# Two-layer attention and convolution block: value sums over eight key tiles at a time, and a third score bank

**Profile.** One profiled execution on the slowest core, in us unless ns is written; L12 is line 12 of the kernel. 1 busy time (PEld: TensorE's weight loads), 2 busy tenths in 40 slices (PEclk: granted clock), 3 DMA queues, 4 the chain that ended last, 5 costly groups with the idle time before them and its releaser, 6 DMA issues. The chain is left out here.

```text
span 2865.3 us, 47980 instructions
## 1 busy us (share of the span) xinstructions
PE 2671.6 (93%) x12668; PEld 1497.5 (52%) x12668; DVE 1923.4 (67%) x3021; ACT 1920.5 (67%) x3324; POOL 407.4 (14%) x1356
## 2 busy tenths in 40 slices
PE   6999899998999988999889998999999999999978
PEld 3454465544655456554565545655456554555536
DVE  5786486755777467784767846787376873777725
ACT  3577656785577855777557775577755777567755
POOL 0022100221012200122001220012200222002220
PEclk8899999999999999999999999999999999999989
DMA  3000311012100021001210011100211002110001
GB/s 97 23 26 15 85 37 32 26 31 69 48 27 21 29 74 44 26 23 43 58 45 26 26 53 49 46 21 25 73 35 42 26 18 76 32 42 27 22 6 44
DMA packets 140966, 112.31 MB, mean 39 GB/s; under 512 B 9546, under 2 KB 135466, under 8 KB 140810
## 3 DMA queue, kind: packets, MB, share of 16 engines
q1 hardware_dynamic: 140810, 110.35, 13.4%
HBM read 51.60 MB, written 25.17 MB: 27 GB/s over the span
## 5 line engine op out<-in xcount | busy, mean ns | idle before, releaser
L573 DVE TENSOR_REDUCE MP<-PS 128x1 f32<-128x1024 f32 (+1 forms) x1024 | 1219.1, 1220 | 439.7 <-PE PS L851 439.6
L459 ACT ACTIVATE PE_<-PS 128x512 f32<-128x512 f32 x2048 | 1107.4, 596 | 384.6 <-PE PS L932 377.0
L932 PE MATMUL PS<-QA,KA 128*128 (+1 forms) x2048 | 733.4, 439 | 24.1 <-ACT PE_ L459 17.2
L851 PE MATMUL PS<-KA,QC 128*128 128x512 f32 (+1 forms) x2048 | 671.3, 434 | 15.4 <-issue 12.6
L932 PEld LDWEIGHTS PS<-QA,KA 128*128 128x128 f32 x2048 | 349.2, 190 | 566.4 <-ACT PE_ L459 489.8
L904 PE MATMUL PS<-PE_,V 128*32 128x512 f32 x4096 | 547.3, 606 | 0.2
L851 PEld LDWEIGHTS PS<-KA,QC 128*128 128x128 f32 x2048 | 385.2, 196 | 127.8 <-issue 44.8
L1027 PE MATMUL PS<-XNT,W 96*128 (+1 forms) x768 | 362.9, 625 | 19.8 <-issue 19.8
L328 POOL TENSOR_TENSOR TMP<-ST 128x4 f32<-128x4 f32 x192 | 36.1, 205 | 2042.3 <-DVE ST L607 2042.3
L1056 PE MATMUL PS<-W,T 128*128 128x192 f32 x1536 | 284.0, 339 | 39.3 <-DVE X L738 26.9
L1056 PEld LDWEIGHTS PS<-W,T 128*128 128x128 f32 x1536 | 265.3, 198 | 63.2 <-ACT T L498 55.1
(11 more groups left out here) (89 smaller groups left out, 1662.8 us busy)
## 6 DMA issues: line engine op xcount, KB each, us to landing
XL<-in_x SPq DMA_DIRECT2D x64, 384.0 KB, 3.6
XR<-in_x SPq DMA_DIRECT2D x64, 384.0 KB, 3.3
out_x<-X SPq DMA_DIRECT2D x64, 384.0 KB, 2.6
QC<-QA SPq DMA_DIRECT2D x208, 64.0 KB, 1.8
QA<-QA SPq DMA_DIRECT2D x64, 128.0 KB, 2.4
KA<-KA SPq DMA_DIRECT2D x64, 128.0 KB, 2.4
QC<-QA SPq DMA_DIRECT2D x8, 384.0 KB, 2.9
W<-in_fc SPq DMA_DIRECT2D x2, 288.0 KB
```

Of the source, the lines that this page charges most:

```text
L459: nc.scalar.activation(PE_[:, t % PS_SLOTS, :], PS[:, score_bank(j, t), :], ACT.Exp).then_inc(exp_done, 1)
L573: nc.vector.tensor_reduce(where, PS[:, bank:bank + 2, :], AX.XY, ALU.max).then_inc(max_done, 1)
L851: ins = nc.tensor.matmul(PS[:, bank + h, :], QC[:, slot * P:(slot + 1) * P], keys, start=True, stop=True)
L932: nc.tensor.matmul(PS[:, score_bank(j, t), :], KA[:, t * P:(t + 1) * P], QA[:, bass.ds(j * CH, CH)], start=True, stop=True).then_inc(s2_do ...
```

**Starting point.**

| what | value |
|---|---|
| median of three runs | 2871.74 us (2870.63 to 2872.43) |
| the profiled execution: its own time, its span | 2867.23 us, 2865.3 us |
| granted TensorE clock, mean over the span | 0.961 |
| busy: TensorE, VectorE, ScalarE, GpSimd | 93%, 67%, 67%, 14% |
| exponentials (L459) | 2048, 1107.4 us busy |
| score products (L932), maxima products (L851) | 2048 each, 733.4 and 671.3 us busy |
| value sums (L904) | 4096 instructions, 547.3 us busy |
| reductions of the maxima (L573) | 1024, 1219.1 us busy |
| last group of one image (copies of its sums start at 979.73 and 1000.93) | 21.20 us apart |

**Task.**

```python
def layer0(x):                       # x: 8 images of 64x64 tokens, 192 channels, float32
    q, k, v = x @ w_q, x @ w_k, x @ w_v          # 24 channels each
    beta = softmax(q @ k.T)                      # 4096 x 4096 per image
    return gamma * (beta @ v) @ w_o + x

def layer1(x):
    xn = layer_norm(x) * norm_w + norm_b
    d = argmax(selector(mean |gradients of xn.mean(-1)|))   # one scan direction per image
    h = gelu(conv3(scan(xn, d) @ fc1_w + fc1_b))
    return x + unscan(h @ fc2_w + fc2_b)

out = layer1(layer0(x))
```

**Patch.** Eight key tiles make one set of value sums, formed right behind the scores of the same eight tiles; before, four tiles made one set, a quad later. The scores take three banks in the order 4, 5, 7 within each eight tiles, and bank 7 is lent to the residual products and transposes at the end of each eight. In each pair of score products the maxima product comes first. The output projections of group j - 1 stand at the ends of the first two octets of group j, and the transposes of group j - 2 at the ends of the last two (in the last group those of j - 2 and j - 1 both stand between its scores). VectorE does the residual additions behind the fourth and the eighth reduction of a group, and ScalarE copies the sums at the group's start and normalises at its end. The core of the diff:

```diff
-WARM = 4
+OCT = 8
-NQ = NT // WARM
-PS_SLOTS = 8
+NQ = NT // OCT
+PS_SLOTS = OCT
+RING = (4, 5, 7)
@@ score_bank
-            return (4, 5, 0, 1)[t % 4] if isinstance(j, int) and j == NCH - 1 else 4 + t % 2
+            return (4, 5, 0, 1)[t % 4] if isinstance(j, int) and j == NCH - 1 else RING[t % OCT % 3]
@@ ScalarE
-            def attend(b, j, with_max, with_out):
+            def attend(b, j, with_out, with_turned):
+                last = isinstance(j, int) and j == NCH - 1
+                if with_out:
+                    copy_sums(b, j - 1)
                 for t in range(NT):
-                    if t % WARM == 0:
-                        act.wait_ge(pv_done, b * (NCH * NQ) + j * NQ + (t // WARM + 1))
+                    if t % OCT == 0:
+                        act.wait_ge(pv_done, b * (NCH * NQ) + j * NQ + (t // OCT + 2))
                     act.wait_ge(s2_done, b * (NCH * NT) + j * NT + (t + 1))
                     nc.scalar.activation(PE_[:, t % PS_SLOTS, :], PS[:, score_bank(j, t), :], ACT.Exp).then_inc(exp_done, 1)
+                    if with_turned:
+                        if t == (3 if last else 3 * OCT - 1):
+                            if not last:
+                                act.wait_ge(xnt_done, b * (2 * NCH) + j * 2 - 1)
+                                maximum_row(j + 1, PS[HC:HC + 1, 7, :])
+                            copy_xnt(b, j - 2, 0)
+                        if t == (OCT - 1 if last else NT - 1):
+                            copy_xnt(b, j - 2, 1)
+                    elif t == 3 * OCT - 1:
+                        act.wait_ge(mrow_done, b * 3 + j + 2)
+                        maximum_row(j + 1, PS[0:1, 7, :])
                     if with_out:
-                        if t == 3:
-                            copy_sums(b, j - 1)
-                        if t in (19, 21, 23, 25):
-                            normalise(b, j - 1, (t - 19) // 2)
-                        if t == 27 and with_max:
-                            maximum_row(b, j + 1)
-                        if t in (27, 31):
-                            copy_xnt(b, j - 1, 0 if t == 27 else 1)
+                        if t == (3 * OCT - 1 if last else NT - 1):
+                            for u in range(TC):
+                                normalise(b, j - 1, u)
+                    if last and t in (NT - 5, NT - 1):
+                        copy_xnt(b, j - 1, 0 if t == NT - 5 else 1)
@@ VectorE
+                maxima(0, 4)
+                if with_out:
+                    add_layer0(b, j - 1, 0)
+                    token_statistics(b, j - 1, 0)
+                maxima(4, 8)
+                if units:
+                    join_max(b, j + 1, j * (4 * QT) + (AHEAD + 2 * QT))
+                    dve.wait_ge(nm_ready, b * NCH + j + 2)
+                if with_out:
+                    add_layer0(b, j - 1, 1)
+                    token_statistics(b, j - 1, 1)
+                maxima(8, 4 * QT)
@@ TensorE
+            def sums(b, j, q):
...
+                for g in range(OCT):
+                    t = OCT * q + g
+                    e = g % 4
+                    if e == 0:
+                        pe.wait_ge(exp_done, b * (NCH * NT) + j * NT + (t + 4 + 2))
+                    ins = nc.tensor.matmul(PS[e * G:(e + 1) * G, 6, :], V[:, t, :], PE_[:, t % PS_SLOTS, :],
+                                           start=(q == 0 and g < 4), stop=(q == NQ - 1 and g >= 4))
                 ins.then_inc(pv_done, 1)
...
+                for p in range(NT // 2):
+                    maxima(p)
+                    scores(2 * p)
+                    scores(2 * p + 1)
+                    if last:
+                        if p in (1, 3):
+                            transpose_xn(b, j - 2, p // 2)
+                        if p in (4, 6):
+                            output_projection(b, j - 1, p // 2 - 2, j * 2 - 2)
+                        if p in (13, 15):
+                            transpose_xn(b, j - 1, (p - 13) // 2)
+                    if p % 4 == 3:
+                        q = p // 4
+                        if not last:
+                            if (with_out and q < 2) or q == 2 or with_turned:
+                                pe.wait_ge(exp_done, b * (NCH * NT) + j * NT + (OCT * q + OCT))
+                                carry(pe)
+                            if with_out and q < 2:
+                                output_projection(b, j - 1, q, None)
+                            if with_turned and q == 2:
+                                pe.wait_ge(nm_ready, b * NCH + j + 2)
+                                carry(pe)
+                                transpose_xn(b, j - 2, 0, HC + 1)
+                            elif with_turned and q == 3:
+                                transpose_xn(b, j - 2, 1)
+                            elif q == 2:
+                                maximum_row(b, j + 1, 7)
+                        sums(b, j, q)
```

More of the change, by code:

```diff
@@ L193, in score_bank @@
         def score_bank(j, t):
-            return (4, 5, 0, 1)[t % 4] if isinstance(j, int) and j == NCH - 1 else 4 + t % 2
-        def row_bank(j):
-            return 3 if isinstance(j, int) and j == 0 else 7
+            return (4, 5, 0, 1)[t % 4] if isinstance(j, int) and j == NCH - 1 else RING[t % OCT % 3]
         def hidden_bank(m):
@@ L297, in _ @@
                 prepare(b + 1)
-                with sp.Fori(0, NCH - 2) as c:
+                with sp.Fori(0, NCH - 3) as c:
                     store(b, c)
                 first_window(b + 1)
-                store(b, NCH - 2)
-                store(b, NCH - 1)
+                for c in range(NCH - 3, NCH):
+                    store(b, c)
             attention(B - 1)
@@ L440, in turn, with maximum_row @@
                     copy_xnt(b, NCH - 1, 1)
[L442 to L451, removed]
-            def attend(b, j, with_max, with_out):
+            def maximum_row(j, source):
+                nc.scalar.activation(QA[0:1, bass.ds(j * CH, CH)], source, ACT.Copy).then_inc(qm_ready, 1)
@@ L459, in attend @@
                     nc.scalar.activation(PE_[:, t % PS_SLOTS, :], PS[:, score_bank(j, t), :], ACT.Exp).then_inc(exp_done, 1)
-                    if with_out:
-                        if t == 3:
-                            copy_sums(b, j - 1)
-                        if t in (19, 21, 23, 25):
-                            normalise(b, j - 1, (t - 19) // 2)
-                        if t == 27 and with_max:
-                            maximum_row(b, j + 1)
-                        if t in (27, 31):
-                            copy_xnt(b, j - 1, 0 if t == 27 else 1)
-                    elif t == 17:
-                        maximum_row(b, j + 1)
@@ L472, in attention @@
-            def attention(b):
-                maximum_row(b, 0)
-                attend(b, 0, True, False)
-                with act.Fori(1, NCH - 1) as j:
+                    if with_turned:
[9 more added lines that the diff above has]
+                        maximum_row(j + 1, PS[0:1, 7, :])
@@ new lines, in attend @@
+                    if with_out:
+                        if t == (3 * OCT - 1 if last else NT - 1):
[3 more added lines that the diff above has]
+                        copy_xnt(b, j - 1, 0 if t == NT - 5 else 1)
+            def attention(b):
+                act.wait_ge(mrow_done, b * 3 + 1)
+                maximum_row(0, PS[0:1, 3, :])
+                attend(b, 0, False, False)
+                attend(b, 1, True, False)
+                with act.Fori(2, NCH - 1) as j:
@@ L476, in attention @@
                     attend(b, j, True, True)
-                attend(b, NCH - 1, False, True)
+                attend(b, NCH - 1, True, True)
             def hidden_chunk(b, c, s):
@@ L611, in attend, with maxima @@
             def attend(b, j, units, with_out):
-                for u in range(max(units, 1)):
-                    if u < units:
+                def maxima(first, last):
+                    for u in range(first, min(last, units)):
                         take_max(b, j * (4 * QT) + (AHEAD + u), (u // QT + FIRST) % 4, u % QT, 2 * (u % 2))
[L616 to L628, removed]
+                maxima(0, 4)
[10 more added lines that the diff above has]
+                maxima(8, 4 * QT)
             def attention(b):
@@ L858, in scores_ahead, with output_projection @@
                                    1 if isinstance(quarter, int) and quarter == 0 else 2)
[L860 to L866, removed]
+            def output_projection(b, j, h, turned):
                 if h == 0:
                     pe.wait_ge(pvs_ready, b * NCH + j + 2)
-                    pe.wait_ge(xnt_a, b * (2 * NCH) + j * 2)
+                    if turned is not None:
+                        pe.wait_ge(xnt_a, b * (2 * NCH) + turned)
                 pe.wait_ge(x1_ready, b * (2 * NCH) + j * 2 + (h + 2))
@@ L882, in transpose_xn @@
                     pe.wait_ge(x1_ready, b * (2 * NCH) + j * 2 + 4)
-                    if rows > HC:
```

(56 more changed lines are left out.)

**After the run.** The edit cost 1.6% of the run time.

| | before | after |
|---|---|---|
| median | 2871.38 us (2870.63 to 2872.43) | 2916.52 us (2914.67 to 2919.36) |
| ratio, 95% interval | | 1.0158 [1.014, 1.0175] |
| span of the profiled execution | 2865.3 us | 2917.4 us |
| attention of the third image, from the copy of its first maxima to the copy of its last sums | 218.11 us | 225.73 us |

A forecast was written before the change was run, and what follows sets the result against it. The prediction took each octet to be bound by a serial chain through VectorE's reductions, about 6.7 us; per image -2.2 + 1.1 + 3.1 = +2.0 us, over eight images 16 us, giving 2886 us, range 2832 to 2940.

The forecast's parts named there:

- its sum of 2.0 us per image: Attention, per image: -2.2 for groups 0 and 1, +1.1 for groups 2 to 6, +3.1 for the last group.
- a serial chain now ties each octet: All eight PE_ slots belong to one octet, so its exponentials wait for the previous octet's sums; before, four slots stayed ahead.
- The saving of switches: TensorE's value sums: two sets in a row 1.85 instead of 2.00 us; with the scores' switch roughly 0.3 per eight tiles.
- the switch of the scores: TensorE, before the second set of sums: this switch goes too, within roughly 0.3 us saved per eight tiles.
- Which chain ends an octet: Octet end: VectorE's two 1.22 us reductions before the fourth maxima product give about 6.7 us, 6.95 with residual additions; ScalarE 6.6.
- the 6.45 us that the forecast held possible without that wait: Octets with residual work, fourth maxima product never waiting for VectorE: groups 1 to 6 gain 1 us each; faster, chance 0.33.
- Groups 2 to 6: Four octets give 27.3 us, bunched ScalarE work at group's end adds about 0.3: 27.6, 0.2 to 0.3 over before.
- Groups 0 and 1: First two query groups: less residual work, so they gain about 1.6 and 0.6 us.
- The last group: No maxima products to fill the waits: about 24.3 us against 21.2 before, 3.1 worse.

**Why the time rose by 45 us, and where the prediction was right and wrong.**

The forecast was 2886 us, 0.5% slower (its sum of 2.0 us per image makes 2888); measured were 2916.5 us, 1.6% slower. That a serial chain now ties each octet (a set of eight key tiles) held: eight exponentials, the residual work, the sums and the next octet's first score follow one another, and ScalarE stands still in between. Which engine ends that chain, and how long it is, did not hold. That the direction came out right was in part luck, since an error of the other sign stood in for the missing time (the last group, below).

The main cause of the rise is the order in the pairs. The change puts a maxima product ahead of the first two scores of each octet, on that chain: 1.00 us from the end of the sums to the next exponential, and 0.53 where the scores come first, so the maxima product is about 0.46 us of it. With the two scores put ahead again in every pair, and all else of the change kept, the kernel took 2862.7 us instead of 2916.5: 54 us less, and 9 less than before the change (0.9969 [0.9957, 0.998]). With that order the rest of the change, value sums over eight tiles included, is therefore a small gain; which of its parts bring it was not tried. The order counts as a whole: with the scores ahead in the first pair of each octet only, the kernel took 2999.8 us, in the other three pairs only 2912.7.

A second part of the rise stands in the waits: up to three waits behind the one for an octet's sixth exponential are passed one by one after it ends. With those of the transposes moved ahead of it the kernel took 2890.4 us, 26 less. The two were not tried together, so their sum isn't known. By place, over the eight images, groups 3 to 5 make 30 of the 51 us, group 0 and the start ahead of its first exponential 13, groups 2 and 6 5 each; groups 1 and 7 give 2 back.

Point by point:

- **The saving of switches** was forecast as sixteen matmuls in 1.85 us instead of twice 1.00. The trace shows 926.23 to 928.08: 1.85. The Trainium skill ("TensorEngine Tiling (Array Packing)", Key Properties) says that changing the tiling mode drains TensorE. By that rule, with sums that use 32 columns of the array between products that use 128, fewer changes save time; the trace agrees, with 0.15 us per eight tiles. The forecast's other 0.15 us, for the switch of the scores, no run shows apart.
- **Which chain ends an octet** was the step that failed first. The forecast took VectorE's (the fourth maxima product behind two reductions), 6.7 us or 6.95 with residual additions, over ScalarE's, which it put at 6.6 without giving terms. ScalarE's is the longer one: 7.23, 7.10, 7.36 and 6.94 us in the four octets of group 4. In it the sums take the forecast's 1.85 us. The residual product takes 0.85 us until the sums start, where the forecast had 0.55 for that work (0.57 to 0.61 held for the transposes). The rest takes 4.40 to 4.89 us, where 6.6 leaves 4.2: 3.05 to 3.13 for six exponentials, 0.28 to 0.76 from the sixth to the residual work, 1.00 to 1.08 from the end of the sums to the next exponential. With VectorE's reductions halved the kernel gained 29 us, and the octets of groups 4 and 5 lost only 0.06 to 0.13 us each: VectorE did not end them, it only slowed the exponentials (3.05 us for six instead of 3.12), and the 6.45 us that the forecast held possible without that wait did not come (7.02 in the second octet). The two chains lie close, though: with the scores ahead in every pair, the second octet of group 4 falls by only 0.28 us of the 0.46, as the fourth maxima product's wait for VectorE then comes last; halving the reductions there too brings 34 us more.
- **Groups 2 to 6** were to lose 0.2 to 0.3 us each. Groups 3 to 5 lost 1.30 to 1.37, group 2 lost 0.59 and group 6 nothing in the third image. (In the fifth to seventh image group 6 lost 1.65; there the granted clock fell, to a mean of 0.57 over the 3.9 us from 1702.50 in the fifth.) Group 2 has the same work as 3 to 5 but is written out, while those are in a loop with a counter in a register: from the sixth exponential to the residual product its second octet takes 0.14 us, theirs 0.28. That the counts of the waits are worked out there is the likely reason; it was not tried.
- **Groups 0 and 1** were to gain 1.6 and 0.6. Group 1 gained 0.11. Group 0 lost 2.40 in the third image, 1.98 of it in its first octet and 0.42 in the other three. That image is the worst: over the eight, group 0 lost 0.95 on average (in the fourth it gained 0.39), and the start ahead of its first exponential grew by 0.70, which the scores put ahead in every pair took back (3.82 us before, 4.53 after, 3.84 with that order). The forecast had no term for a lower clock there. Windows of that first octet, of the kernel before (length, busy time of TensorE, its weight loads, VectorE, ScalarE and GpSimd, granted clock, DMA share, GB/s):

```profile
785.90:788.60 2.70, 0.95 (x3) 0.56 (x3) 0.00 (x0) 1.08 (x2) 0.00 (x0) 1.00 0.50 154
788.60:792.10 3.50, 3.23 (x7) 2.04 (x8) 2.35 (x2) 1.28 (x3) 0.00 (x0) 0.56 0.02 5
```

and of the kernel after:

```profile
799.70:802.80 3.10, 0.96 (x3) 0.48 (x3) 1.21 (x1) 0.60 (x1) 0.00 (x0) 0.76 0.45 135
802.80:808.40 5.60, 5.58 (x13) 4.12 (x13) 2.95 (x4) 2.83 (x6) 0.00 (x0) 0.52 0.02 5
```

TensorE stood for about 2 us in both (2.70 and 3.10 us with 0.95 and 0.96 busy). The clock that it then got was the lower level, 1.2 GHz: before, for most of 3.5 us (0.56 on average); after, for nearly all of 5.6 us (0.52) and part of the 3.1 us ahead of them (0.76). Why it stayed low longer was not tried, and it isn't so in every image: in the fourth it was low for some 7.0 us before (0.51) and 3.7 after (0.54).
- **The last group** was to lose 3.1 us, and took 23.21 against 23.13. This was a misreading: its 21.20 us before were counted from copy to copy of the sums. Before, that copy stood behind the group's fourth exponential, as ScalarE's timeline of the kernel before shows:

```profile
977.80 2.06 ACT L459 ACTIVATE PE_<-PS 128x512 f32<-128x512 f32 x4 [0.35 <-PE PS L932]
979.73 0.63 ACT L400 ACTIVATE PVS<-PS 128x512 f32<-128x512 f32 x1
...
1000.93 0.60 ACT L400 ACTIVATE PVS<-PS 128x512 f32<-128x512 f32 x1 [0.71 <-PE PS L904]
```

The same place in the kernel after:

```profile
998.33 0.58 ACT L397 ACTIVATE PVS<-PS 128x512 f32<-128x512 f32 x1
...
998.81 2.02 ACT L452 ACTIVATE PE_<-PS 128x512 f32<-128x512 f32 x4
...
1022.02 0.60 ACT L397 ACTIVATE PVS<-PS 128x512 f32<-128x512 f32 x1 [0.70 <-PE PS L908]
```

At 977.80 four exponentials of the last group run ahead of the copy at 979.73; after, the copy at 998.33 comes first. The interval before therefore held 28 of the 32 tiles. Counted from the first exponential, the groups are equal, and the 23.21 us after are 1.1 below the 24.3 that the forecast had for them. This error stood in for the others: without the 3.1 us the forecast's sum would have been 1.1 us less per image, and the change 9 us faster.

**What to carry to other kernels.**

When work is gathered into larger sets, follow the slowest round trip between two engines from one set to the next, and look at what stands first in the in-order queue where a set starts: here putting the scores that ScalarE waits for ahead of the maxima product in every pair, some 0.46 us earlier where an octet starts, gave 54 us. A product that may wait for a third engine belongs behind those for which somebody waits, and waits that are long fulfilled belong ahead of the one that ends last. Before an interval is used as a baseline, count the instructions inside it.

**What the runs showed of the hardware that was not expected.**

- A wait passed by TensorE's queue has a price of its own when it stands behind the one that ends last. In the third octets of groups 3 to 5 the transposes started 0.76 us after the sixth exponential with the other waits behind that wait, and 0.31 us with them ahead of it.
- A waiting matmul holds all behind it. With the scores ahead only in the first pair of an octet, a third maxima product that waited 0.39 us for VectorE, with scores behind it, lengthened six exponentials from 3.15 to 4.06 us, and the kernel from 2916.5 to 2999.8 us. The Trainium skill ("TensorE: Matmul & The Clock Gate", The mechanism) calls the matmuls strictly first in, first out; the trace agrees.
